# Row sums ahead of the last value sum, scaling between them, and GpSimd summing ten of sixteen blocks in the last three chunks

## The chip, the cores and the metric

The kernel is one program on one core of a Trainium2 chip. The metric is the time of one execution on the device in microseconds (us); less is better.

## What is computed

Two layers over 8 sequences of 256 tokens with 128 features (2048 tokens in all, float32). Each layer normalizes the tokens, computes an attention branch `s` and a feed-forward branch `g`, and gives `x + s * silu(g)`. The change lies in the last quarter of the second layer:

```python
# attention: 16 heads of 8, a softmax over 44 shifted keys (only 16 distinct shifts below 256)
for i, off in enumerate(OFFSETS):
    if off >= N: continue
    out = out + attn[..., i:i+1] * (v if off == 0 else shift(v, off))
s = gathered * sigmoid(x @ w_gate + b_gate) @ w_out + b_out
# feed-forward: soft mixture, 64 experts with 32 slots each (2048 slots)
C = softmax(logits, over the 64 experts, for each slot position)
Y = einsum('tznp,npH->tzH', C, Y_tilde)
x = x + s * silu(Y)
```

The harness gives the second layer the output of the first, and the biases and weights are drawn larger than in a fresh network.

## The kernel before

The program is written out by hand for each engine: every engine has its own list of instructions, and semaphores order them across engines. Nothing is scheduled by a tool. The last stage works on 8 chunks `c` of 256 tokens (`NC` = 8, `CH` = 256). For each chunk the 2048 slots lie as 16 blocks of 128 slots by 256 tokens in a buffer `E[k]`, `k = c % 2`: even chunks in `l_Z`, odd ones in `l_ew`.

For each chunk:

- TensorE forms the logits (`logits_b`, L1446 to L1449) and ScalarE takes their exponentials into `E[k]`, two blocks an instruction (L1186, semaphore `exb`).
- The sum over the 16 blocks is shared. GpSimd adds blocks 0 to 7 as a tree in `half_sums`: four with four (L1072, 1024 elements), two with two (L1074, 512), one with one (L1076, 256), and raises `sum2_ready`. VectorE adds blocks 8 to 15 with one reduction in `sums_b` (L1305) and raises `sum_ready`.
- TensorE's `denominators` adds both over the partitions (L1456 for GpSimd's part, L1458 for VectorE's). The second one raises `den_ready`.
- VectorE's `weigh` takes the reciprocal (L1309) and multiplies `E[k]` by it in four instructions (L1313). The last chunk is weighed in two halves of 128 tokens, with a reciprocal and four products each.
- TensorE's `outputs` multiplies by the experts' outputs (L1466; L1503 for the last chunk).

The attention's value sum runs between these steps. For each of the 16 shifts `t` GpSimd makes a product in `value_products` (L1083, `pv_prod`) into one of two buffers, and VectorE adds it to an accumulator in PSUM in `add_pv` (L1300, `pv_add`). GpSimd may start product `t` when sum `t - 2` is done. Two tables place this work: `PV_MADE` says how many products GpSimd makes after its half sums of a chunk, and `PV_ADDED` how many sums VectorE does ahead of and behind the weighing of a chunk. Products and sums get shorter with the shift: sums 12, 13, 14 and 15 have 1536, 1280, 1024 and 512 elements.

After sum 15, VectorE scales the accumulator by the softmax denominators (L1320, `att_ready`). SyncE then stores it to DRAM (L1027), waits until that has landed, and reads it back transposed in 8 transfers (L1030, `att_back`). VectorE multiplies it by the gate in two halves (L1340, `gated`), TensorE projects it (L1507, `proj`, four groups of four tiles), and VectorE multiplies by the feed-forward branch and adds to the residual (L1346 and L1349, four times). SyncE stores the output (L1033).

TensorE's last steps stand in this order: half of the outputs of chunk 6, the denominators of chunk 7, the other half of chunk 6, a matmul for the projection's bias (L1497, which waits for `att_ready`), the outputs of chunk 7 (L1503), the projection (L1507).

Of the kernel before, what the change touches and what calls it, by code (L numbers as in the profile page):

```python
# [13 lines left out]
ALU = mybir.AluOpType  # L14
ACT = mybir.ActivationFunctionType
AX = mybir.AxisListType
# [10 lines left out]
NPT = NP // P  # L27
# [19 lines left out]


PV_MADE = (1, 2, 2, 2, 2, 3, 4, 0)
PV_ADDED = ((0, 1), (1, 1), (1, 1), (1, 1), (1, 1), (1, 2), (2, 2), (0, 0))  # L50
ROWS_OF = (slice(0, 5), slice(5, NS))
RECIP_AT = 5

# [36 lines left out]
def build(nc, a, out):  # L90
    ctx = ExitStack()
    with ctx:
# [824 lines left out]
        def layer1_block():  # L917

            att_d = nc.dram_tensor("a1_att_d", [BATCH, HEADS, HD, SEQ], F32, kind="Internal").ap()
            with ExitStack() as c:  # L920
# [14 lines left out]
                q, kk = (qkT[:, j, :].rearrange("p (b n) -> p b n", b=BATCH) for j in range(2))  # L935
# [23 lines left out]
                E = (Z[:, :, :].rearrange("p k z -> p (k z)").rearrange("p (j q) -> p j q", j=NPT),  # L959
                     flat_ew[:, 0:NPT * CH].rearrange("p (j q) -> p j q", j=NPT))  # L960
                esum = flat_ew[:, NPT * CH:(NPT + 2) * CH].rearrange("p (k q) -> p k q", k=2)
# [3 lines left out]
                fours, twos, esum2 = room(0, 4), room(4, 2), room(6, 2)  # L965
# [45 lines left out]
                with nc.Block() as block:  # L1011
# [25 lines left out]
                    def _(pool):  # L1037
                        link = pool_chain.on(pool)
# [28 lines left out]
                        def half_sums(c, k):  # L1067

                            pool.wait_ge(exb, 8 * c + 4)
                            if c >= 2:  # L1070
                                pool.wait_ge(den_ready, c - 1)
                            nc.gpsimd.tensor_tensor(fours, E[k][:, 0:4, :], E[k][:, 4:8, :], ALU.add).then_inc(fours_ready, 1)  # L1072
                            pool.wait_ge(fours_ready, c + 1)
                            nc.gpsimd.tensor_tensor(twos, fours[:, 0:2, :], fours[:, 2:4, :], ALU.add).then_inc(twos_ready, 1)  # L1074
                            pool.wait_ge(twos_ready, c + 1)
                            nc.gpsimd.tensor_tensor(esum2[:, k, :], twos[:, 0, :], twos[:, 1, :], ALU.add).then_inc(sum2_ready, 1)  # L1076

                        def value_products(t, k):
# [18 lines left out]
                        for c in range(NC):  # L1097
                            half_sums(c, c % 2)
                            row_sum(c - 1) if 1 <= c <= 4 else None
                            for t in range(sum(PV_MADE[:c]), sum(PV_MADE[:c + 1])):  # L1100
                                value_products(t, t % 2)
# [114 lines left out]
                    def _(dve):  # L1216
                        link = dve_chain.on(dve)
# [75 lines left out]
                        def add_pv(t, k):  # L1293
                            dve.wait_ge(pv_prod, t + 1)
                            off = OFFS[t]
                            if t == 0:
                                nc.vector.tensor_copy(acc_all, prod[:, k, :, :]).then_inc(pv_add, 1)
                            else:
                                dve.wait_ge(pv_add, t)
                                nc.vector.tensor_tensor(acc_all[:, :, off:], acc_all[:, :, off:], prod[:, k, :, off:], ALU.add).then_inc(pv_add, 1)  # L1300

                        def sums_b(c, k):

                            dve.wait_ge(exb, 8 * c + 8)
                            nc.vector.tensor_reduce(esum[:, k, :], E[k][:, NPT // 2:, :].rearrange("p j q -> p q j"), AX.X, ALU.add).then_inc(sum_ready, 1)  # L1305

                        def weigh(c, k, cols_of=slice(0, CH)):
                            dve.wait_ge(den_ready, c + 1)
                            nc.vector.reciprocal(inv_p[:, cols_of], den_p[:, cols_of]).then_inc(inv_ready, 1)  # L1309
                            dve.wait_ge(inv_ready, c + 1 + cols_of.start // P)  # L1310
                            for n in range(4):
                                part = E[k][:, 4 * n:4 * n + 4, cols_of]
                                nc.vector.tensor_tensor(part, part, inv_p[:, cols_of].unsqueeze(1).broadcast_to([P, 4, cols_of.stop - cols_of.start]), ALU.mult).then_inc(ct, 1)  # L1313

                        added = 0
                        for c in range(NC):
                            before, after = PV_ADDED[c]
                            if c == NC - 1:
                                dve.wait_ge(pv_add, NO)
                                nc.vector.tensor_tensor(acc[:, :, :], acc_all, den.unsqueeze(1).broadcast_to([P, HD, SEQ]), ALU.mult).then_inc(att_ready, 1)  # L1320
                            sums_b(c, c % 2)
                            for t in range(added, added + before):
                                add_pv(t, t % 2)
                            if c < NC - 1:
                                weigh(c, c % 2)
                            else:
                                for t in range(TPB):
                                    weigh(c, c % 2, slice(t * P, (t + 1) * P))
                            for t in range(added + before, added + before + after):
                                add_pv(t, t % 2)  # L1330
                            added += before + after
                            if c == RECIP_AT:
                                dve.wait_ge(den_sum, 1)
                                link(nc.vector.reciprocal(den, den))
# [210 lines left out]
```

## Time and profile before

| | us |
|---|---|
| median of 3 runs (510.5 to 511.24) | 511.03 |
| the profiled execution | 508.2 |
| its span | 506.4 |
| GpSimd busy | 334.3 (66%) |
| VectorE busy | 404.9 (80%) |
| TensorE busy | 423.1 (84%) |

The span runs from the first to the last record on the engines. Every instant below is counted from the start of the span. A row of a timeline gives start, length, engine, line and operation, with the tiles written and read. VectorE's instructions overlap by some 0.09 us in the records, so the start of the next one is the better measure of how long one holds the engine.

### The profile page before, as it was taken

The page shows a single profiled execution, that of the slowest core. Times are in us where ns is not written, and L with a number is a line of the kernel's source. Part 1 is how long each engine was busy: PE and PEld are TensorE (multiplying, and loading weights), DVE is VectorE, ACT ScalarE, POOL GpSimd, SP SyncE. Part 2 cuts the span into 40 slices and gives each one's busy share as a digit, 9 for nine tenths or more (in the row PEclk, how much of TensorE's full clock was granted, in tenths as well). Part 3 has the DMA queues.
Part 4 walks back from the last instruction along what each step waited for, and adds up shares of the span by engine and source line. Part 5 has one row for each costly group of instructions (what it writes and reads, how often), then busy time and mean ns, then how long its engine had stood idle before and what let it go on. Part 6 is the DMA issues. An engine that isn't in the chain of part 4 may idle for free.

```text
span 506.4 us, 8488 instructions
## 1 busy us (share of the span) xinstructions
PE 423.1 (84%) x2802; PEld 325.3 (64%) x2810; DVE 404.9 (80%) x688; ACT 240.6 (48%) x535; POOL 334.3 (66%) x238
## 2 busy tenths in 40 slices
PE   3958998978645567999999995697979999998875
PEld 2947897966534433555555552472869999998775
DVE  6483777562678539999999995999769899899984
ACT  1155566538563165666666654652552233431700
POOL 5517665535773028999999999300478999998550
PEclk9966999999986699999999999887999999999988
DMA  7812232411111039900000000000000000000042
GB/s 222 265 61 82 83 86 69 69 38 50 50 51 30 0 114 219 246 3 0 0 0 0 0 1 0 2 7 6 1 1 0 2 1 0 0 2 0 12 157 83
DMA packets 26600, 25.48 MB, mean 50 GB/s; under 512 B 3539, under 2 KB 22483, under 8 KB 26182
## 3 DMA queue, kind: packets, MB, share of 16 engines
q1 hardware_dynamic: 24294, 20.39, 14.9%
q0 software_dynamic: 2272, 4.66, 3.7%
q8 instruction: 19, 0.31, 0.2%
q14 instruction: 15, 0.12, 0.1%
HBM read 18.27 MB, written 6.76 MB: 49 GB/s over the span
## 4 chain that ended last, share of the span: by engine, by line
POOL 23%; PE 18%; DVE 14%; issue 8%; ACT 1%; POOLq 0%; DVEq 0%
POOL l_Z L1051 11%; POOL l_Z L1047 9%; PE l_banks L1466 5%; DVE l_banks L1300 3%; PE l_banks L1446 2%; PE l_banks L1449 2%; DVE l_Z L1313 2%; PE l_banks L1447 2%; PE l_banks L1448 2%; DVE prod L1250 1%; PE l_banks L1503 1%; DVE l_banks L1309 1%; POOL prod L1083 1%; PE l_banks L1408 1%; DVE l_ew L1305 1%
## 5 line engine op out<-in xcount | busy, mean ns | idle before, releaser
L1378 PE MATMUL l_banks<-l_Z,l_xs 128*128 128x512 f32 x128 | 63.2, 616 | 7.2 <-POOL l_Z L1051 6.9
L1047 POOL TENSOR_TENSOR l_Z<-l_Z,l_am 128x1024 f32<-128x1024 f32 x32 | 61.2, 1913 | 5.4 <-DVE g_ffn L1223 4.9
L1083 POOL TENSOR_TENSOR prod<-sc,l_v 128x2048 f32<-128x2048 f32 (+15 forms) x16 | 59.8, 3763 | 5.7 <-ACT sc L1197 3.1
L323 POOL DMA_INDIRECT l_xg<-l_x_d,l_source x39 | 38.0, 974 | 37.1 <-PE l_lg L453 17.3
L1051 POOL TENSOR_TENSOR l_Z<-l_Z,l_sr 128x1024 f32<-128x1024 f32 x32 | 61.3, 1917 | 1.5 <-DVE l_sr L1229 1.5
L462 PE MATMUL l_lg<-l_xT,l_wj 128*128 128x128 f32 x312 | 44.6, 288 | 5.0 <-DVE l_fu L767 3.5
L1446 PE MATMUL l_banks<-xhl,ph 128*128 128x256 f32 (+1 forms) x128 | 47.4, 370 | 0.4 <-ACT l_ew L1186 0.4
L1132 ACT ACTIVATE l_Z<-l_Z 128x1024 f32<-128x1024 f32 x32 | 33.9, 1060 | 26.5 <-POOL l_Z L1047 26.5
L462 PEld LDWEIGHTS l_lg<-l_xT,l_wj 128*128 128x128 f32 x312 | 39.3, 198 | 9.4 <-DVE l_wj L773 6.5
L1366 PE MATMUL l_banks<-ph,l_xth 128*128 128x512 f32 x64 | 42.9, 670 | 2.6 <-DVE g_ffn L1223 2.6
L1125 ACT ACTIVATE l_Z<-l_banks 128x1024 f32<-128x1024 f32 x32 | 32.7, 1023 | 21.1 <-PE l_banks L1369 21.1
L1378 PEld LDWEIGHTS l_banks<-l_Z,l_xs 128*128 128x128 f32 x128 | 21.7, 189 | 31.7 <-issue 20.1
L1227 DVE TENSOR_REDUCE l_sr<-l_Z 128x32 f32<-128x1024 f32 x32 | 38.7, 1210 | 2.5 <-ACT l_Z L1132 2.5
L1220 DVE TENSOR_REDUCE l_am<-l_Z 128x32 f32<-128x1024 f32 x32 | 37.9, 1186 | 2.4 <-ACT l_Z L1125 2.2
L1223 DVE TENSOR_REDUCE g_ffn<-l_banks 128x1024 f32 (+1 forms) x32 | 38.8, 1212 | 0.0
L773 DVE COPY l_wj<-qkT 128x512 f32 x39 | 21.3, 547 | 21.7 <-PE l_lg L462 18.1
L1449 PE MATMUL l_banks<-l_bT,rows 128*128 128x256 bf16 (+1 forms) x128 | 36.2, 283 | 0.0
L1447 PE MATMUL l_banks<-xhl,ph 128*128 128x256 f32 (+1 forms) x128 | 36.0, 281 | 0.0
L1448 PE MATMUL l_banks<-xhl,pl 128*128 128x256 f32 (+1 forms) x128 | 35.7, 279 | 0.0
L1072 POOL TENSOR_TENSOR l_ew<-l_Z 128x1024 f32<-128x1024 f32 x4 | 10.7, 2665 | 37.3 <-ACT l_Z L1186 37.3
L1466 PE MATMUL l_banks<-s_att,l_Z 128*128 128x128 f32 x256 | 32.1, 289 | 3.2 <-DVE l_Z L1313 3.2
L1466 PEld LDWEIGHTS l_banks<-s_att,l_Z 128*128 128x128 f32 x256 | 31.8, 206 | 3.8 <-issue 3.6
(309 smaller groups left out, 1136.4 us busy)
## 6 DMA issues: line engine op xcount, KB each, us to landing
l_y_d<-l_yo SPq DMA_DIRECT2D x39, 64.0 KB, 1.5
x_res<-in_x SPq DMA_DIRECT2D x4, 256.0 KB, 3.5
qkT<-in_gating SPq DMA_DIRECT2D x1, 1024.0 KB, 7.7
qkT<-in_up SPq DMA_DIRECT2D x1, 1024.0 KB, 10.0
l_x_d<-xn SPq DMA_DIRECT2D x4, 256.0 KB, 5.9
prod<-in_phiT SPq DMA_DIRECT2D x1, 1024.0 KB, 4.8
a_v_d<-prod SPq DMA_DIRECT2D x1, 1024.0 KB, 3.9
l_v<-a_v_d SPq DMA_DIRECT2D x8, 128.0 KB, 4.9
```

Of the source, the lines that this page charges most:

```text
L462: last = nc.tensor.matmul(gu(j)[:, n * P:(n + 1) * P], wj[:, j % 2, n * P:(n + 1) * P], xT[:, j % 2, :], start=True, stop=True)
L1047: nc.gpsimd.tensor_tensor(zhalf(v), zhalf(v), over_slots(am, v), ALU.subtract).then_inc(zs, 1)
L1051: nc.gpsimd.tensor_tensor(zhalf(v), zhalf(v), over_slots(sr, v), ALU.mult).then_inc(dn, 1)
L1083: nc.gpsimd.tensor_tensor(prod[:, k, :, off:], sc[:, t:t + 1, off:].broadcast_to([P, HD, SEQ - off]), vv[:, :, 0:SEQ - off], ALU.mult).the ...
L1223: nc.vector.tensor_reduce(bh, lg_half(v).rearrange("p (n s) -> p s n", s=SLOTS), AX.X, ALU.max).then_inc(mx, 1)
L1366: nc.tensor.matmul(lg[:, n, :], xth[:, k, :], ph[:, sl], start=True, stop=False)
L1378: last = nc.tensor.matmul(acc_p[:, n, :], xs[:, k, :], Z[:, k, n * BANK:(n + 1) * BANK], start=False, stop=True, skip_group_check=True)
L1446: nc.tensor.matmul(dst, ph[:, sl], xh[:, tokens], start=True, stop=False)
L1447: nc.tensor.matmul(dst, ph[:, sl], xl[:, tokens], start=False, stop=False)
L1448: nc.tensor.matmul(dst, pl[:, sl], xh[:, tokens], start=False, stop=False)
L1449: last = nc.tensor.matmul(dst, rows[:, sl], bt, start=False, stop=True)
L1466: last = nc.tensor.matmul(y_p[:, t * D:(t + 1) * D], E[k][:, jj, t * P:(t + 1) * P], Y[:, jj, :], start=jj == 0, stop=jj == NPT - 1)
```

## The change

It does three things.

- In chunks 5, 6 and 7 GpSimd adds a further instruction to its half sums: blocks 8 and 9 are added to the pair `twos` ahead of the last addition. VectorE's reduction then covers six blocks (10 to 15) in place of eight.
- In chunk 7 the reduction (`sums_b`) stands ahead of the scaling.
- The last value sum, number 15, moves from the end of chunk 6 into chunk 7, behind the reduction and ahead of the scaling.

```diff
-PV_ADDED = ((0, 1), (1, 1), (1, 1), (1, 1), (1, 1), (1, 2), (2, 2), (0, 0))
+PV_ADDED = ((0, 1), (1, 1), (1, 1), (1, 1), (1, 1), (1, 2), (2, 1), (1, 0))
+POOL_BLOCKS = (8, 8, 8, 8, 8, 10, 10, 10)
...
                             pool.wait_ge(twos_ready, c + 1)
+                            if POOL_BLOCKS[c] > 8:
+                                pool.wait_ge(exb, 8 * c + 5)
+                                link(nc.gpsimd.tensor_tensor(twos, twos, E[k][:, 8:10, :], ALU.add))
                             nc.gpsimd.tensor_tensor(esum2[:, k, :], twos[:, 0, :], twos[:, 1, :], ALU.add).then_inc(sum2_ready, 1)
...
-                            nc.vector.tensor_reduce(esum[:, k, :], E[k][:, NPT // 2:, :].rearrange("p j q -> p q j"), AX.X, ALU.add).then_inc(sum_ready, 1)
+                            nc.vector.tensor_reduce(esum[:, k, :], E[k][:, POOL_BLOCKS[c]:, :].rearrange("p j q -> p q j"), AX.X, ALU.add).then_inc(sum_ready, 1)
...
                             before, after = PV_ADDED[c]
+                            sums_b(c, c % 2)
+                            for t in range(added, added + before):
+                                add_pv(t, t % 2)
                             if c == NC - 1:
                                 dve.wait_ge(pv_add, NO)
                                 nc.vector.tensor_tensor(acc[:, :, :], acc_all, den.unsqueeze(1).broadcast_to([P, HD, SEQ]), ALU.mult).then_inc(att_ready, 1)
-                            sums_b(c, c % 2)
-                            for t in range(added, added + before):
-                                add_pv(t, t % 2)
                             if c < NC - 1:
                                 weigh(c, c % 2)
```

VectorE's list from the weighing of chunk 6 to the first half of chunk 7's weighing, before (`l_Z` is chunk 6, `l_ew` chunk 7; 128x8x128 is value sum 14, 128x8x64 is value sum 15, `qkT` is what the scaling writes):

```order
L1313 TENSOR_TENSOR l_Z<-l_Z,l_banks 128x1024 x4
L1300 TENSOR_TENSOR l_banks<-l_banks,prod 128x8x128
L1300 TENSOR_TENSOR l_banks<-l_banks,prod 128x8x64
L1320 TENSOR_TENSOR qkT<-l_banks,l_m 128x2048
L1305 TENSOR_REDUCE l_ew<-l_ew 128x256
L1309 RECIPROCAL l_banks<-l_banks 128x128
L1313 TENSOR_TENSOR l_ew<-l_ew,l_banks 128x4x128 x4
```

The same place in the changed program (its lines are numbered four to seven higher):

```order
L1317 TENSOR_TENSOR l_Z<-l_Z,l_banks 128x1024 x4
L1304 TENSOR_TENSOR l_banks<-l_banks,prod 128x8x128
L1309 TENSOR_REDUCE l_ew<-l_ew 128x256
L1304 TENSOR_TENSOR l_banks<-l_banks,prod 128x8x64
L1327 TENSOR_TENSOR qkT<-l_banks,l_m 128x2048
L1313 RECIPROCAL l_banks<-l_banks 128x128
L1317 TENSOR_TENSOR l_ew<-l_ew,l_banks 128x4x128 x4
```

The reduction has moved ahead of value sum 15 and of the scaling; the number of VectorE's instructions is the same.

GpSimd's list from the half sums of chunk 6 to those of chunk 7, before (four, two, one, then the products of shifts 12 to 15, then the half sums of chunk 7):

```order
L1072 TENSOR_TENSOR l_ew<-l_Z 128x1024
L1074 TENSOR_TENSOR l_ew<-l_ew 128x512
L1076 TENSOR_TENSOR l_ew<-l_ew 128x256
L1083 TENSOR_TENSOR prod<-sc,l_v 128x8x192
L1083 TENSOR_TENSOR prod<-sc,l_v 128x8x160
L1083 TENSOR_TENSOR prod<-sc,l_v 128x8x128
L1083 TENSOR_TENSOR prod<-sc,l_v 128x8x64
L1072 TENSOR_TENSOR l_ew<-l_ew 128x1024
L1074 TENSOR_TENSOR l_ew<-l_ew 128x512
L1076 TENSOR_TENSOR l_ew<-l_ew 128x256
```

The same place in the changed program:

```order
L1073 TENSOR_TENSOR l_ew<-l_Z 128x1024
L1075 TENSOR_TENSOR l_ew<-l_ew 128x512
L1079 TENSOR_TENSOR l_ew<-l_ew,l_Z 128x512
L1080 TENSOR_TENSOR l_ew<-l_ew 128x256
L1087 TENSOR_TENSOR prod<-sc,l_v 128x8x192
L1087 TENSOR_TENSOR prod<-sc,l_v 128x8x160
L1087 TENSOR_TENSOR prod<-sc,l_v 128x8x128
L1087 TENSOR_TENSOR prod<-sc,l_v 128x8x64
L1073 TENSOR_TENSOR l_ew<-l_ew 128x1024
L1075 TENSOR_TENSOR l_ew<-l_ew 128x512
L1079 TENSOR_TENSOR l_ew<-l_ew 128x512
L1080 TENSOR_TENSOR l_ew<-l_ew 128x256
```

One instruction of 512 elements (L1079) has come into each set of half sums, ahead of the products that follow it on the same engine. Chunk 5 has the same addition ahead of its three products.

## Rows read from the trace of the kernel before

**Rows 1.** Chain that ended last, from 466 us (start, us, what)

```profile
466.09 1.77 DVE l_banks L1300
...
477.75 2.29 DVE qkT L1320
480.04 3.58 DVE l_ew L1305
...
483.67 1.22 PE l_banks L1458 x2
484.88 4.43 PE l_banks L1466 x32
489.31 0.86 PE l_banks L1497 x2
490.17 7.14 PE l_banks L1503 x64
497.32 0.91 PE l_banks L1507 x8
```

**Rows 2.** VectorE's timeline of chunks 6 and 7 and the tail

```profile
462.46 3.72 DVE L1305 TENSOR_REDUCE l_ew<-l_Z 128x256 f32<-128x2048 f32 x1
...
469.36 1.76 DVE L1309 RECIPROCAL l_banks<-l_banks 128x256 f32<-128x256 f32 x1
...
475.69 1.22 DVE L1300 TENSOR_TENSOR l_banks<-l_banks,prod 128x1024 f32<-128x1024 f32 x1
...
484.92 0.97 DVE L1309 RECIPROCAL l_banks<-l_banks 128x128 f32<-128x128 f32 x1 [1.31 <-PE l_banks L1458]
...
491.71 2.35 DVE L1340 TENSOR_TENSOR prod<-prod,xnT 128x1024 f32<-128x1024 f32 x2
498.32 0.69 DVE L1346 TENSOR_TENSOR prod<-l_banks,g_ffn 128x512 f32<-128x512 f32 x1 [4.25 <-PE l_banks L1507]
```

**Rows 3.** Who waited for whom from 420 us (total, times, longest)

```profile
PE l_banks L1458 <- DVE l_ew L1305: 6.7, 2, 5.0
```

**Rows 4.** GpSimd's timeline of chunks 5 to 7

```profile
443.00 4.14 POOL L1083 TENSOR_TENSOR prod<-sc,l_v 128x1856 f32<-128x1856 f32 x1
...
457.29 1.27 POOL L1074 TENSOR_TENSOR l_ew<-l_ew 128x512 f32<-128x512 f32 x1
458.64 0.73 POOL L1076 TENSOR_TENSOR l_ew<-l_ew 128x256 f32<-128x256 f32 x1
459.33 3.46 POOL L1083 TENSOR_TENSOR prod<-sc,l_v 128x1536 f32<-128x1536 f32 x1
462.74 2.91 POOL L1083 TENSOR_TENSOR prod<-sc,l_v 128x1280 f32<-128x1280 f32 x1
...
468.00 2.42 POOL L1083 TENSOR_TENSOR prod<-sc,l_v 128x1024 f32<-128x1024 f32 x1 [2.35 <-DVE l_banks L1300]
```

**Rows 5.** VectorE's groups by shape (busy, mean ns of one)

```profile
L1305 DVE TENSOR_REDUCE l_ew<-l_ew 128x256 f32<-128x2048 f32 x4 | 14.9, 3737 | 0.0
L723 DVE TENSOR_REDUCE l_pos<-l_where 128x32 f32<-128x256 f32 x1 | 0.4, 419 | 0.0
```

**Rows 6.** SyncE's queue: the attention's store, and its eight reads

```profile
480.07 0.33 SPq L1027 DMA_DIRECT2D a_att_d<-qkT  x1
483.93 3.65 SPq L1030 DMA_DIRECT2D prod<-a_att_d  x8
```

**Rows 7.** Stretches: PE, PEld, DVE, ACT, POOL busy, PEclk, DMA share, GB/s

```profile
485.00:486.00 1.00, 1.00 (x7) 1.00 (x7) 0.97 (x2) 0.00 (x0) 1.00 (x1) 0.50 0.84 241
488.00:489.00 1.00, 1.00 (x11) 1.00 (x11) 1.00 (x2) 0.00 (x0) 0.37 (x1) 1.00 0.79 246
489.00:490.00 1.00, 1.00 (x5) 0.53 (x5) 0.96 (x3) 0.38 (x1) 0.00 (x0) 1.00 0.05 17
```

**Rows 8.** GpSimd's first half sum, beside VectorE's L1291

```profile
360.99 3.48 POOL L1072 TENSOR_TENSOR l_ew<-l_Z 128x1024 f32<-128x1024 f32 x1 [35.20 <-ACT l_Z L1186]
...
374.29 2.36 POOL L1072 TENSOR_TENSOR l_ew<-l_ew 128x1024 f32<-128x1024 f32 x1
```

## The prediction, made before the run

> **What bounds the kernel now.** I read the page's busy times first (they stand in the table above). No engine is full; the busiest, TensorE, has 84%. So the average decides nothing, and the stretch that the change touches must be read by its own chain. Next I read the chain that ended last, from 466 us on. It stays on VectorE for a long stretch: sum 12 at 466.09, the scaling at 477.75, the reduction of chunk 7 at 480.04. Then it passes to TensorE at 483.67: denominators, the second half of chunk 6's outputs, the bias matmul, chunk 7's outputs to 497.31, and the first projection group to 498.23 [rows 1]. Behind that, VectorE's tail starts at 498.32 [rows 2] and everything to the end of the span (8.1 us) follows from it.
>
> Third, the waits. TensorE waits twice for the reduction, 6.7 us in all, and 5.0 us of it ahead of chunk 7's denominators [rows 3]. It has nothing else to do there. VectorE is the busy one, and of what it does ahead of that hand-over, the scaling and sum 15 aren't needed by TensorE's denominators. VectorE's timeline shows where the other users of its results stand [rows 2], GpSimd's where products and half sums end [rows 4], and SyncE's queue when the attention travels [rows 6].
>
> **The change part by part.** Times are from the start of the span. "Step" is from one start to the next.
>
> *GpSimd's extra addition, three times.* It has 512 elements, as L1074 has, and waits as that does. L1074 starts at 457.29 and the next at 458.64: 1.35 us a time [rows 4]. Lower bound 1.27, the bare length. Upper bound: once the 1024-element addition took 3.48 in place of 2.36 us [rows 8], a factor of 1.47, which would make 1.35 into 1.98. I take 1.35, since the rows in this stretch run at the short length. Blocks 8 and 9 have long been written when it starts, so its wait costs nothing. Queued behind it are the products:
> - Chunk 5: product 9 ends at 443.00 + 1.35 + 4.14 = 448.49, where VectorE began sum 9 right behind its full reduction. VectorE's shorter reduction ends 0.9 earlier and then waits for the product. So the reduction's gain in chunk 5 buys nothing; with VectorE's old start of that sum some 0.07 ahead of 448.49, it is 0.07 late.
> - Chunk 6: two additions are now ahead, 2.70 us. Product 12 ends at 459.33 + 2.70 + 3.46 = 465.49 and product 13 at 462.74 + 2.70 + 2.91 = 468.35.
> - Chunk 7: GpSimd sat idle for 2.35 us ahead of product 14, waiting for sum 12 [rows 4]. That wait takes up most of the first 2.70 us, so the half sums of chunk 7 come 0.35 late by them and 1.35 by their own addition. They end about 478, and VectorE's part comes later than that. Hidden.
>
> *VectorE's reduction over six blocks.* It holds VectorE 3.63 us (462.46 to 466.09 [rows 1, 2]), and its mean length is 3.74 [rows 5]. A reduction of 256 elements in adjacent places takes 0.42 [rows 5]. With a start-up of some 0.15 (an estimate from these two rows and others like them), 3.59 over 2048 is 1.75 ns an element here, and 0.27 over 256 is 1.05 ns there. What I can't see is whether the dearer part goes with the elements read or with the 256 results. If with the elements, a quarter less saves 512 x 1.75 ns = 0.90 us; if with the results, 512 x 1.05 ns = 0.54 us. I take 0.88, nearly the first: this reduction is the one that steps over memory.
>
> The page "VectorE: DVE Perf Modes" of the Trainium skill (the perf-mode tier table) gives the reduction one element a cycle, which would save the 0.54 of the second case. "SBUF — State Buffer" (Door 1, the note on cachelines) says that each access that crosses to a new 16-byte line pays a penalty, which is a price per element read and gives the first case. The row of 3.74 us for 2048 elements contradicts the first page and agrees with the second. By the first page the gain summed up below would be 0.35 us smaller.
>
> *Chunk 6 on VectorE.* The reduction starts at 462.46 + 0.07 = 462.53 and the next step at 465.28. Sum 12 waits for product 12 and starts at 465.51, where it was 466.09. Sum 13 was ready at about 467.9; now it waits for product 13 until 468.37, and the reciprocal follows at 469.80, where it was 469.36: VectorE is 0.44 late. So here the gain of 0.81 on the reduction (465.37 against 466.18) goes to TensorE's denominators of chunk 6 alone; TensorE reaches the end of chunk 7's logits that much earlier, and waits there for the weighing or for GpSimd's half sums. VectorE's weighing of chunk 6 and sum 14 come 0.44 late, sum 14 at 476.13.
>
> *The new order in chunk 7.* Sum 14 holds VectorE 1.13. The reduction runs from 477.27 to 480.13 (it ended at 483.62). So TensorE's denominators start at 480.20, not 483.67: 3.47 us earlier. Sum 15 starts at 480.05 and ends at 480.76, the scaling at 480.80 and ends at 483.09, against 480.04: the attention leaves 3.05 us later. The reciprocal of chunk 7 starts at 483.01, where it was 484.92, so the weighing is done 1.9 us earlier, at 489.8. TensorE's denominators are ready long before, so the wait of 1.31 us that stood there [rows 2] is gone.
>
> *The three chains that meet at the tail.*
> - TensorE: it takes the same steps as in [rows 1], 3.47 us earlier: chunk 6's second half to 485.84, the bias matmul (its `att_ready` is there since 483.1), chunk 7's outputs from 486.70 to 493.84. Their weights come from 484.7 on (the first half) and by 489.8 (the second, needed from 490.3): no wait. The first projection group would be out at 494.75.
> - The attention: store issued at 480.07, reads at 483.93 [rows 6]. The DMA share is 0.79 up to 489.0 and 0.05 in the microsecond after [rows 7], so the last read landed between 489.1 and 489.6: 9.1 to 9.5 us after the scaling's end. VectorE came for it only at 491.71 [rows 2], so 2.1 us of it lay hidden. Now it is there at 492.2 to 492.6, and VectorE, free at 489.8, waits. The gate's two products take 2.35 us and end at 494.8.
> - VectorE's tail needs both. It starts at 494.9 to 495.1, where it was 498.32. The rest is as before.
>
> The sum: 498.32 - 495.0 = 3.3 us. The span goes from 506.4 to about 503.1. The profiled execution itself was 508.2 us, 1.8 above its span and 2.8 below the median of the runs. I take the difference over to the median: 511.03 - 3.3 = 507.7 us, 0.65% less. A measurement of this kernel can tell about 0.2% (1.0 us) from no change.
>
> *TensorE's clock.* It fell during the 5.0 us wait: the granted clock is 0.50 (1.2 GHz) from 485 to 486 and 1.00 again from 488 [rows 7]. Now the wait is about 2.4 us, so it may stay high. That could give TensorE's chain up to (1.22 - 0.6) + (4.43 - 3.6) = 1.4 us, with the warm lengths being half of what 64 such matmuls take in the 7.14 us of L1503 [rows 1] and an estimate for the denominators. It buys nothing, because the attention's chain then ends last, at 494.8.
>
> **The rivals.**
> - *The forecast*, both chains end within 0.3 us of each other: 507.7, its own range 507.2 to 508.4. Chance 0.60.
> - *The reduction's dear part goes with its results.* Chunks 5 and 6 are bound by products and don't notice; chunk 7's reduction ends 0.35 later, and both chains with it: gain 2.95, 508.1. For it: nothing but that a quarter less input has no row. Against it: the short cheap reduction with 32 results [rows 5]. Chance 0.14. This is what the Trainium skill's page on VectorE gives.
> - *GpSimd's additions are dearer, or the attention's way is longer.* At 1.98 us an addition, product 13 is 1.26 later, and everything behind it: gain 2.0, 509.0. The same from a way through DRAM that takes 10.6 us. For it: VectorE now leans on GpSimd twice and on the DMA once, with no slack. Against it: all later additions of 1024 took 2.4 us. Chance 0.14.
> - *No change that can be measured.* The reads of the attention land some 2.5 us later than I count, and VectorE's gate waits for them: 510.3. Chance 0.06.
> - *Slower.* The attention now leaves 3.05 us later and nothing covers it any longer. It decides when the way from the scaling's end to the last read takes more than 12.8 us (the tail's old start, 498.32, less the gate's 2.35 and a hand-over is 495.9, and the scaling ends at 483.1), where the rows show 9.1 to 9.5: at 14.5 the tail would start 1.7 later than before, 512.7. What could do it is that the reads meet other work than they did, but nothing else uses the DMA then. Chance 0.06.
>
> **How the numbers follow.** The predicted time is that of the likeliest. The range leaves out the two last cases and reaches from a gain of 4.1 (a saving as great as the 0.90 and reads that land early, with the warm clock) to the third case with 0.9 us more: 506.9 to 509.9. Faster by over 0.2%: 0.60 + 0.14 + 0.14 = 0.88. Within: 0.06. Slower: 0.06.
>
> **What the profile of the changed kernel would show.** The reductions of chunks 5 to 7 at 2.8 us (3.2 in the second case). The new addition at 1.3 us, three times. VectorE waiting for GpSimd's products ahead of sums 9, 12 and 13, about 1 us each at 9 and 13, and a little at 12. TensorE's wait ahead of chunk 7's denominators down from 5.0 to about 2.4 us. VectorE waiting 2 to 3 us ahead of the gate (L1344) for the DMA, which it didn't before. The tail's first product about 3.3 us earlier, and no wait in front of it longer than some tenths. If the gate starts later than 493.5, or the addition takes over 1.6 us, the prediction is wrong.

## The result: 506.46 us against 510.5, and the profile after

The changed kernel took 506.46 us (median of 7 runs, 505.59 to 507.11); the kernel before, run beside it, 510.5 us (median of 7, 508.16 to 511.32). The ratio is 0.9926 with a 95% interval of 0.9903 to 0.9949: 3.8 us less, between 2.6 and 5.0. The forecast of 507.7 has the right sign and its gain of 3.3 us lies in that interval, but the time lies below the range of 506.9 to 509.9.

The profiled execution took 507.11 us, with a span of 505.4. That is only 1.0 under the span before, and its stretch of chunks 5 to 7 starts 1.42 us later (446.18 where it was 444.76). That delay arose ahead of everything that was changed, so instants can't be compared as they stand. In what follows I compare the **stage**: from the start of chunk 5's reduction (L1305 before, L1309 after) to the first product of the tail (L1346 before, L1350 after). Before it took 498.32 - 444.76 = 53.56 us, after 497.24 - 446.18 = 51.06: 2.50 less.

VectorE's timeline of the changed kernel, from chunk 5's reduction to the tail, to be read against [rows 2]:

```profile
446.18 2.86 DVE L1309 TENSOR_REDUCE l_ew<-l_ew 128x256 f32<-128x1536 f32 x1
449.96 2.10 DVE L1304 TENSOR_TENSOR l_banks<-l_banks,prod 128x1856 f32<-128x1856 f32 x1 [0.92 <-POOL prod L1087]
...
464.00 2.86 DVE L1309 TENSOR_REDUCE l_ew<-l_Z 128x256 f32<-128x1536 f32 x1
466.94 1.77 DVE L1304 TENSOR_TENSOR l_banks<-l_banks,prod 128x1536 f32<-128x1536 f32 x1
469.82 1.50 DVE L1304 TENSOR_TENSOR l_banks<-l_banks,prod 128x1280 f32<-128x1280 f32 x1 [1.11 <-POOL prod L1087]
...
478.68 2.79 DVE L1309 TENSOR_REDUCE l_ew<-l_ew 128x256 f32<-128x1536 f32 x1
481.38 0.69 DVE L1304 TENSOR_TENSOR l_banks<-l_banks,prod 128x512 f32<-128x512 f32 x1
482.11 2.29 DVE L1327 TENSOR_TENSOR qkT<-l_banks,l_m 128x2048 f32<-128x2048 f32 x1
484.31 0.95 DVE L1313 RECIPROCAL l_banks<-l_banks 128x128 f32<-128x128 f32 x1
...
494.70 2.36 DVE L1344 TENSOR_TENSOR prod<-prod,xnT 128x1024 f32<-128x1024 f32 x2 [3.52 <-DMA prod<-a_att_d]
497.24 0.69 DVE L1350 TENSOR_TENSOR prod<-l_banks,g_ffn 128x512 f32<-128x512 f32 x1 [0.18 <-PE l_banks L1511]
```

The three shorter reductions stand there with 2.8 to 2.9 us. Behind the first of them VectorE waits 0.92 us for GpSimd's product, and ahead of the sum with 1280 elements 1.11 us, as worked out. The scaling ends at 484.40, after the reduction. And the gate (L1344) has a wait of 3.52 us in front of it, for the DMA: before there was none.

GpSimd's half sums of chunk 6 in the changed kernel, against [rows 4]:

```profile
457.61 2.38 POOL L1073 TENSOR_TENSOR l_ew<-l_Z 128x1024 f32<-128x1024 f32 x1
460.07 1.27 POOL L1075 TENSOR_TENSOR l_ew<-l_ew 128x512 f32<-128x512 f32 x1
461.41 1.27 POOL L1079 TENSOR_TENSOR l_ew<-l_ew,l_Z 128x512 f32<-128x512 f32 x1
462.77 0.72 POOL L1080 TENSOR_TENSOR l_ew<-l_ew 128x256 f32<-128x256 f32 x1
```

The new addition takes 1.27 us and 1.36 with its hand-over (461.41 to 462.77).

TensorE's timeline of the kernel before, from chunk 7's second denominators:

```profile
483.67 1.22 PE L1458 MATMUL l_banks<-l_ew,same_slot 128*128 128x256 f32 x2 [5.04 <-DVE l_ew L1305]
484.68 4.63 PE L1466 MATMUL l_banks<-s_att,l_Z 128*128 128x128 f32 x32
```

and its last steps in the changed kernel:

```profile
479.40 0.67 PE L1460 MATMUL l_banks<-l_ew,same_slot 128*128 128x256 f32 x2 [0.54 <-POOL l_ew L1080]
481.52 0.70 PE L1462 MATMUL l_banks<-l_ew,same_slot 128*128 128x256 f32 x2 [1.45 <-DVE l_ew L1309]
482.06 3.73 PE L1470 MATMUL l_banks<-s_att,l_Z 128*128 128x128 f32 x32
485.63 1.02 PE L1501 MATMUL l_banks<-l_ew,l_first_row 128*128 128x512 f32 x2
486.49 7.31 PE L1507 MATMUL l_banks<-s_att,l_ew 128*128 128x128 f32 x64
495.97 3.84 PE L1511 MATMUL l_banks<-l_ew,prod 128*128 128x128 f32 x32 [2.18 <-DVE prod L1344]
```

TensorE waits 1.45 us for the reduction where it waited 5.04. Its second denominators take 0.70 us, not 1.22, and the second half of chunk 6's outputs 3.73, not 4.63. The granted clock says why. Before, it read 0.50 (1.2 GHz) from 483.6 to 486; in the changed kernel it reads 1.00 (2.4 GHz) in every stretch from 480 to 487, also through these outputs (the number ahead of the last two is the clock):

```profile
482.00:483.00 1.00, 1.00 (x11) 0.97 (x10) 0.96 (x2) 0.00 (x0) 0.91 (x1) 1.00 0.00 0
```

Chunk 7's outputs are done at 493.80, and then TensorE stands idle for 2.18 us until the gate's first half is there. That wait is new, and it says which chain ends last now.

The chain that ended last says the same (start, us, what):

```profile
482.11 2.30 DVE qkT L1327
484.41 0.02 issue
484.43 3.84 DMA a_att_d<-qkT
...
488.65 0.69 SPq L1031
...
491.75 2.92 DMA prod<-a_att_d
494.67 0.02 issue
494.70 1.24 DVE prod L1344
495.93 0.04 issue
495.97 1.17 PE l_banks L1511 x8
```

The scaling, the store, the eight reads, the gate, the projection: TensorE's outputs are no longer on it. The row at 488.65 is the issue of the second read, which took 0.69 us; six of the other seven took 0.43. SyncE's queue (start, time to issue):

```profile
484.43 0.33 SPq L1028 DMA_DIRECT2D a_att_d<-qkT  x1
488.28 3.91 SPq L1031 DMA_DIRECT2D prod<-a_att_d  x8
```

The store takes as long as it did (3.85 us to the first read), but from the scaling's end to the gate 10.30 us pass, where I had counted 9.1 to 9.5.

### The profile page after: what moved, and what is told of

Same layout as the page of the kernel before. It is cut to its first block, busy times and chain, and to the rows that moved or that the text cites. A ratio compares the mean times of both kernels' runs of the same rounds, so it can differ in the third digit from the quotient of the medians.

```text
span 505.4 us, 8502 instructions
## 1 busy us (share of the span) xinstructions
PE 426.3 (84%) x2810; PEld 328.4 (65%) x2810; DVE 402.8 (80%) x688; ACT 240.5 (48%) x535; POOL 337.6 (67%) x241
## 4 chain that ended last, share of the span: by engine, by line
POOL 29%; PE 15%; DVE 9%; issue 7%; DMA 1%; ACT 1%; SPq 1%; POOLq 0%; DVEq 0%
POOL l_Z L1052 11%; POOL l_Z L1048 9%; PE l_banks L1470 5%; POOL prod L1087 4%; PE l_banks L1450 2%; PE l_banks L1453 2%; PE l_banks L1451 2%; PE l_banks L1452 2%; DVE prod L1254 1%; POOL l_ew L1073 1%; DVE l_Z L1317 1%; PE l_banks L1412 1%; POOL l_ew L1075 1%; DMA a_att_d<-qkT 1%; PE l_banks L1433 1%
## 5 line engine op out<-in xcount | busy, mean ns | idle before, releaser
L1073 POOL TENSOR_TENSOR l_ew<-l_Z 128x1024 f32<-128x1024 f32 x4 | 10.6, 2662 | 37.4 <-ACT l_Z L1190 37.4
L1304 DVE TENSOR_TENSOR l_banks<-l_banks,prod 128x2040 f32<-128x2040 f32 (+14 forms) x15 | 29.1, 1943 | 7.6 <-POOL prod L1087 7.4
```

## The experiments

All programs were compared by the stage in their profile and by their times. Offsets below are from the start of chunk 5's reduction. "Way" is from the end of the scaling to the start of the gate; in the kernels with the old order it holds no wait for the DMA and is no measure of it. There the landing of the last read tells it. In the first profile of the kernel before that read was issued at 487.15 and landed 2.43 us later, at 489.58, which is 9.5 us behind the scaling's end (480.04); in the second profile it was 9.5 too, and with the blocks only 9.75.

| kernel | chunk 7's reduction ends | scaling ends | way | stage | median, runs | ratio, 95% interval |
|---|---|---|---|---|---|---|
| before, first profile | 38.85 | 35.28 | | 53.56 | 510.5, 7 | |
| before again | 38.86 | 35.29 | | 53.59 | 509.31, 12 | 0.9989, 0.9970 to 1.0009 |
| changed, first profile | 35.29 | 38.22 | 10.30 | 51.06 | 506.46, 7 | 0.9926, 0.9903 to 0.9949 |
| changed again | 35.25 | 38.19 | 10.11 | 50.85 | 506.27, 12 | 0.9938, 0.9915 to 0.9960 |
| order only | 35.77 | 38.70 | 9.92 | 51.17 | 507.01, 12 | 0.9950, 0.9934 to 0.9965 |
| blocks only | 38.40 | 35.71 | | 53.37 | 509.63, 12 | 1.0001, 0.9982 to 1.0020 |
| two queues | 35.28 | 38.22 | 9.59 | 50.35 | 505.19, 6 | 0.9908, 0.9876 to 0.9939 |
| blocks in chunk 7 only | 34.92 | 37.85 | 9.84 | 50.24 | 506.88, 12 | 0.9933, 0.9907 to 0.9960 |
| both of these | 34.91 | 37.84 | 9.61 | 50.00 | 506.54, 6 | 0.9922, 0.9891 to 0.9952 |
| busy front | 35.25 | 38.18 | 9.63 | 50.36 | 507.96, 12 | 0.9946, 0.9924 to 0.9968 |
| changed, half the reads | 35.26 | 38.20 | 7.87 | 48.61 | 506.0, 1 | |
| before, half the reads | 38.89 | 35.31 | | 53.60 | 510.8, 1 | |
| twelve blocks in chunk 7 | 34.06 | 36.99 | 9.95 | 49.49 | 505.83, 6 | 0.9922, 0.9901 to 0.9942 |
| twelve and two queues | 34.04 | 36.98 | 9.60 | 49.13 | 504.16, 6 | 0.9896, 0.9877 to 0.9915 |

The kernel before, in the runs beside these, had medians of 510.5 (7 runs, beside the first profile of the changed kernel), 509.74 (35 runs; before again, changed again, order only, blocks only), 509.63 (23 runs; the next four) and 510.12 (11 runs; the last four). Each row has one profile. With the old order the stage repeats well: 53.56, 53.59 and 53.60. With the new one it is known to about 0.7 us only: the changed kernel and the one with the busy front, which is the same program there, give 51.06, 50.85 and 50.36.

### The same two kernels again

No edit. For the kernel before:

> The kernel before, unchanged, against itself. Theory (the change works in its last stage alone, and runs of one kernel differ by when TensorE's clock is granted in the first layer): ratio 1.000, and its profile differs from the earlier one of the same kernel by one or two steps of 0.5 to 1.5 us at places where the granted clock is low in the one and high in the other, with the last stage alike (tail 53.6 us behind the start of chunk 5's reduction). Rival (the medians of a kernel are fixed, and the extra gain beyond the last stage belongs to the changed program): ratio 1.000 and no such steps.

The stage repeats within 0.03 us (53.56 and 53.59). Its 35 companion runs go from 507.86 to 512.53 though, and the two profiles differ by 1.79 us at chunk 5's start (444.76 and 446.55). Going back through VectorE's instructions, 1.31 us of that come in one step, in the planning of the first layer. TensorE's rows there, first profile of the kernel before:

```profile
19.01 2.91 PE L383 MATMUL l_acc<-sc 128*128 128x128 f32 x12
21.71 1.70 PE L383 MATMUL l_acc<-cols,sc 128*128 128x1 f32 x12
...
23.36 0.68 PE L392 MATMUL l_acc<-l_chosen,l_ones 128*128 128x128 bf16 x15
```

and in the second profile of the same program:

```profile
19.29 2.91 PE L383 MATMUL l_acc<-sc 128*128 128x128 f32 x12
21.99 2.56 PE L383 MATMUL l_acc<-cols,sc 128*128 128x1 f32 x12
...
24.54 1.07 PE L392 MATMUL l_acc<-l_chosen,l_ones 128*128 128x128 bf16 x15
```

The same 15 matmuls take 0.68 us in one and 1.07 in the other, the 12 in front of them 1.70 and 2.56, and those ahead of that are alike. The lengths look like TensorE's clock rising at 22 us in one run and some 5 us later in the other. That is not shown: the granted clock of the stretches reads 0.93 to 1.00 there in both, so the half of the expectation that looked for a low and a high granted clock failed. Of twelve other profiles of this study, two (two queues; twelve and two queues) have the early rise.

For the changed kernel:

> The changed kernel again. Theory: its last stage, from the start of chunk 5's reduction to the first product of the tail, again takes 51.1 us in place of 53.6 (2.5 less), and the ratio of the times is whatever the first layer's clock adds, between 0.992 and 0.996. The attention's way from the scaling's end to the last read is 10.3 us, of which I had counted 9.3. Rival: the stage saves 2.5 and the whole saves 3.8 or more every time, because the changed program is faster in front of chunk 5 too.

The stage took 50.85 us, the way 10.11. The ratio of the times is 0.9938, which on 509.74 us is 3.2 us (2.0 to 4.3), where 3.3 was forecast. The stage alone gives 2.5 and 2.7 us. This interval holds both, and the first comparison's, which begins at 2.6, holds the second, so no gain in front of chunk 5 is shown.

### The two halves of the change

Only the order:

```diff
-POOL_BLOCKS = (8, 8, 8, 8, 8, 10, 10, 10)
+POOL_BLOCKS = (8, 8, 8, 8, 8, 8, 8, 8)
```

> Only the new order in chunk 7 (GpSimd keeps 8 blocks everywhere). Theory: most of the gain. Chunk 7's reduction ends at 480.5 on the old clock of times, TensorE's denominators follow at 480.6, the scaling ends at 483.5, the last read lands 10.3 later at 493.8, and the tail starts at 496.3: 2.0 us of the stage. Rival (the reduction's length decides): under 1 us, since TensorE then still waits for a long reduction.

The stage took 51.17 us, 2.4 less than before where 2.0 was expected, and the ratio is 0.9950: 2.5 us (1.8 to 3.4). The wait ahead of the second denominators was 1.96 us:

```profile
483.02 0.70 PE L1462 MATMUL l_banks<-l_ew,same_slot 128*128 128x256 f32 x2 [1.96 <-DVE l_ew L1309]
```

Only the blocks: the new `POOL_BLOCKS` with the old `PV_ADDED`, and the reduction behind the scaling again:

```diff
-                            sums_b(c, c % 2)
-                            for t in range(added, added + before):
-                                add_pv(t, t % 2)
                             if c == NC - 1:
                                 dve.wait_ge(pv_add, NO)
...
+                            sums_b(c, c % 2)
+                            for t in range(added, added + before):
+                                add_pv(t, t % 2)
```

> Only GpSimd's ten blocks in chunks 5 to 7, with the old order. Theory: the products 12 and 13 come late, VectorE is 0.44 us late at chunk 7's reduction, which is 0.9 shorter and ends 0.4 to 0.5 earlier: TensorE's chain ends last as before, the gain is 0.4 us, and TensorE still waits 4.6 us and finds its clock low. Rival (the shorter reductions bring the gain): 1.5 us or more.

The stage took 53.37 us, 0.2 less, and the times are the same (1.0001). TensorE waits 4.6 us and is then slow:

```profile
485.52 1.21 PE L1462 MATMUL l_banks<-l_ew,same_slot 128*128 128x256 f32 x2 [4.58 <-DVE l_ew L1309]
486.53 4.91 PE L1470 MATMUL l_banks<-s_att,l_Z 128*128 128x128 f32 x32
```

The reduction ends 0.45 us earlier (38.40, not 38.85), as expected; of that 0.2 arrive, because the outputs behind it took 4.91 us against 4.63 in the kernel before. The granted clock was 0.50 there too, from 486 to 488. So the order makes the gain. With it, the blocks bring 0.5 us at the end of the reduction (35.29 against 35.77) and at the scaling's; in the stage the spread of the way (9.6 to 10.3 us) hides how much of it arrives.

### Is the attention's way what ends last?

Half of the eight reads left out, in the changed kernel and in the one before (sequences 4 to 7 then get wrong attention):

```diff
-                        for b in range(BATCH):
+                        for b in range(BATCH // 2):
                             sp.dma_start(attT[:, b, :], att_d[b].rearrange("h d n -> (h d) n")).then_inc(att_back, 16)
...
-                        dve.wait_ge(att_back, 16 * BATCH)
+                        dve.wait_ge(att_back, 16 * (BATCH // 2))
```

> The changed kernel with the first four of the attention's eight reads alone; the other four are left out, so the attention of sequences 4 to 7 isn't the right one. Theory (in the changed kernel the attention's way ends last, with TensorE's chain 1.5 to 2.2 us behind it): the way from the scaling's end to the gate falls to about 8 us, VectorE's gate no longer ends last, and the stage from chunk 5's reduction to the tail takes 48.7 to 49.0 us, bounded by TensorE's chunk 7 outputs. Rival (the DMA's part is not what holds the tail): 50.4 to 51.0 as now.

> The kernel before with the same four of the eight reads left out. Theory: it came for the reads 2 us after they had landed, so the stage takes 53.5 to 53.6 us as it did. Rival: 1 us or more less, as in the changed kernel.

The changed kernel's stage fell to 48.61 us and the way to 7.87; the kernel before stayed at 53.60. In the changed one TensorE goes from chunk 7's outputs into the projection without a wait:

```profile
487.83 7.31 PE L1507 MATMUL l_banks<-s_att,l_ew 128*128 128x128 f32 x64
494.97 3.20 PE L1511 MATMUL l_banks<-l_ew,prod 128*128 128x128 f32 x27
```

This settles it, with one profile of each: in the changed kernel TensorE's chain could have the tail start at 48.6, and the attention's way holds it 2.2 and 2.5 us longer in the changed kernel's two profiles (1.8 in the kernel with the busy front, below, whose stage is the same program). In the kernel before the same reads cost nothing.

Four reads on ScalarE's queue:

```diff
-                        for b in range(BATCH):
+                        for b in range(0, BATCH, 2):
                             sp.dma_start(attT[:, b, :], att_d[b].rearrange("h d n -> (h d) n")).then_inc(att_back, 16)
...
                         for c in (NC - 2, NC - 1):
+                            if c == NC - 1:
+                                act.wait_ge(att_stored, 16)
+                                for b in range(1, BATCH, 2):
+                                    nc.scalar.dma_start(attT[:, b, :], att_d[b].rearrange("h d n -> (h d) n")).then_inc(att_back, 16)
                             act.wait_ge(yb_ready, c + 3)
```

> The changed kernel, with four of the attention's eight reads issued from ScalarE's queue and four from SyncE's, all behind the store. Theory (in the changed kernel the attention's way through DRAM ends last, and half of its second part is the 3.9 us in which eight reads are issued one behind the other): the way from the scaling's end to the last read falls from 10.2 to about 8.5 us, the gate starts 1.7 earlier, and the stage from chunk 5's reduction to the tail's first product takes 49.2 to 49.6 us in place of 51.0, bounded then by TensorE's chunk 7 outputs. Rival (the way is bound by the transfers themselves, which have 0.8 of the DMA engines already): no shorter way, stage 51.0.

The issue of the reads fell from 3.9 to 1.8 us, but the reads then took up to 4.2 us to land, where it had been 2.9 (this view has the four on SyncE's queue and the four on ScalarE's):

```profile
DMA to landing us min/median/max: 2.1/3.1/4.2
```

The way was 9.59 us. With one queue behind the new order the table has six profiles, from 9.63 to 10.30 us with a mean of 9.96, and the three with two queues have 9.59 to 9.61, so two queues save 0.4 us by the means, and not 1.7. The stage, 50.35, lies between the expected 49.2 to 49.6 and the rival's 51.0, and no lower than the 50.36 of the kernel with the busy front, which has one queue. The issue took 2.1 us less and the reads took up to 1.3 us longer to land, which fits a way bound mostly by the transfers and not by their issue.

Blocks in chunk 7 alone, and that with two queues:

```diff
-POOL_BLOCKS = (8, 8, 8, 8, 8, 10, 10, 10)
+POOL_BLOCKS = (8, 8, 8, 8, 8, 8, 8, 10)
```

> The changed kernel with ten blocks for GpSimd in chunk 7 alone. Theory: chunk 5's and 6's extra additions bought nothing and cost VectorE 0.44 us of waiting for product 13, so the scaling ends 0.44 earlier and the stage takes 50.5 us in place of 51.0; the times are 0.4 us under those of the changed kernel. Rival (chunk 6's earlier denominators matter, since TensorE is then ahead for chunk 7): the stage takes 51.3 or more.

> Reads on two queues and ten blocks in chunk 7 alone. Theory: the two add up as far as TensorE's chain lets them: stage 48.8 to 49.2 us, 2.0 under the changed kernel. Rival: no more than the better of the two, since one chain takes over from the other.

The scaling ended at 37.85, 0.35 earlier than in the changed kernel (38.2), against the 0.44 that the additions of chunks 5 and 6 were said to cost. The stages are 50.24 and 50.00, where I expected 50.5 and 48.8 to 49.2. The second is a miss by 0.8 or more: it rested on the 1.7 us that two queues were to save. The medians (506.88 and 506.54) don't show any gain over the changed kernel, and can't: their intervals are 5 to 6 parts in a thousand wide.

Twelve blocks for GpSimd in chunk 7 alone, with one queue and with two:

```diff
-POOL_BLOCKS = (8, 8, 8, 8, 8, 10, 10, 10)
+POOL_BLOCKS = (8, 8, 8, 8, 8, 8, 8, 12)
...
-                            if POOL_BLOCKS[c] > 8:
-                                pool.wait_ge(exb, 8 * c + 5)
-                                link(nc.gpsimd.tensor_tensor(twos, twos, E[k][:, 8:10, :], ALU.add))
+                            for j in range(8, POOL_BLOCKS[c], 2):
+                                pool.wait_ge(exb, 8 * c + j // 2 + 1)
+                                link(nc.gpsimd.tensor_tensor(twos, twos, E[k][:, j:j + 2, :], ALU.add))
```

> The changed order with 12 blocks for GpSimd in chunk 7 alone (two additions more than in the kernel before), 8 in all others. Theory: chunk 7's reduction of four blocks takes 1.9 us in place of 2.8 and ends 0.9 earlier, GpSimd's half sums end just in time, the scaling ends at 36.9 us behind chunk 5's reduction in place of 37.85, and the stage takes 49.3 to 49.9 us. Rival (GpSimd's half sums now end last in front of TensorE's denominators and VectorE's reduction gives nothing more): the scaling is 0.9 earlier all the same, so the stage would fall too; what would not fit is a stage of 50.2 or more.

> The same with the reads on two queues. Theory: the two queues bring 0.2 to 0.4 us more at most, since the way was 9.6 us with them and 9.6 to 10.3 without: stage 49.0 to 49.3, and the median about 1.5 us under the changed kernel's. Rival: the medians are too far spread by the first layer for this to show, and it is no faster than the changed kernel.

The reduction of four blocks took 1.98 us, and TensorE now waits a little for GpSimd's part and no longer for VectorE's:

```profile
478.26 1.98 DVE L1309 TENSOR_REDUCE l_ew<-l_ew 128x256 f32<-128x1024 f32 x1
```

```profile
480.46 0.67 PE L1460 MATMUL l_banks<-l_ew,same_slot 128*128 128x256 f32 x2 [0.84 <-POOL l_ew L1080]
480.97 0.59 PE L1462 MATMUL l_banks<-l_ew,same_slot 128*128 128x256 f32 x2
```

The scaling ends at 37.0 and the stages are 49.49 and 49.13, both as expected. With two queues the median is 504.16 us (6 runs), the lowest of the study, at a ratio of 0.9896 (0.9877 to 0.9915). The stage is 1.9 us under the changed kernel's first; the medians are 2.3 apart.

### Does TensorE's idleness in front make the spread?

```diff
                         pe.wait_ge(consts, 1)
+                        for n in range(16):
+                            nc.tensor.transpose(mo[:, 3, 0:P], ident[:, :], ident[:, :])
                         turn(0)
```

> The changed kernel with 16 more transposes of the identity on TensorE at its start, 1.6 to 6 us, whose result nothing reads, in place of idleness. Theory (runs of one kernel differ in front by where TensorE's clock rises in the planning stretch behind 19 us, early in one profile of six): the clock is up before that stretch, the 15 counting matmuls take 0.7 us and not 1.07, VectorE's planning is 1.3 us earlier as in the first profile of the kernel before, and the median is 1 to 2 us under the changed kernel's. Rival (the spread has another cause, or the clock falls again over the matmuls with 8 columns): the planning stretch as in the other profiles, and the same median.

The rows of the planning stretch are those of the late rise:

```profile
1.59 3.68 PE L365 MATMUL l_lg<-ident 128*128 128x128 f32 x16 [1.59 <-POOL ident L270]
...
21.79 2.56 PE L386 MATMUL l_acc<-cols,sc 128*128 128x1 f32 x12
...
24.34 1.07 PE L395 MATMUL l_acc<-l_chosen,l_ones 128*128 128x128 bf16 x15
```

and the median, 507.96 us, is no lower than the changed kernel's, where 1 to 2 us less were expected. So these 16 transposes don't bring the early rows. One profile alone couldn't say it, since 11 of 14 have the late ones, but the 12 runs show no gain. What decides in a run whether the matmuls are early or late stays open.

## Why the prediction was wrong, and what of it held

**The step that failed** is "I take the difference over to the median: 511.03 - 3.3 = 507.7 us". 511.03 was the median of three runs of a kernel whose runs go from 507.86 to 512.53. Beside the changed kernel, over the seven runs that include these three, its median was 510.5, and over the next 35 it was 509.74: the start was 0.5 to 1.3 us too high. The range was made from bounds on the gain alone, and the uncertainty of the start had no term in it. The sign stood in the same paragraph: the profiled execution took 508.2 us, 2.8 below that median, nearly the width of the range that I then gave (3.0). With 510.5 as the start the same bounds would have run from 506.4 to 509.4, which holds 506.46.

**The gain was sized less well than it looks.** The medians give 3.8 and 3.2 us, and over both comparisons together (42 and 19 runs) 509.88 and 506.35, a difference of 3.5; 3.3 was forecast. But the mechanism of the forecast works in the stage alone, and there the changed kernel's two profiles gain 2.5 and 2.7. The forecast had the stage 0.6 to 0.8 too short, by the attention's way (below). That 3.3 lies so near the medians is in part luck, since their intervals (2.6 to 5.0 and 2.0 to 4.3) can't tell it from 2.7.

Point by point, with offsets from chunk 5's reduction:

- *GpSimd's addition*: 1.35 forecast, 1.36 measured. Products 9 and 13 late, and VectorE's waits of 0.92 and 1.11 us: right. That the shorter reductions of chunks 5 and 6 buy nothing: right, as the kernel with blocks in chunk 7 alone has its scaling 0.35 us earlier (0.44 forecast).
- *The reduction over six blocks*: 2.8 forecast, 2.79 to 2.87 measured, and 1.98 over four blocks. From 2048 to 1536 to 1024 elements it falls by 0.9 each time, with 256 results each time, so the price goes with the elements read; the rival that put it with the results (3.2 us) is out. This agrees with the note on cachelines in the Trainium skill's "SBUF — State Buffer" (Door 1) and not with the one element a cycle of its "VectorE: DVE Perf Modes" (the perf-mode tier table), by which 512 elements would be worth about 0.54 us, an estimate. That the steps of 1 KB are what makes an element dear is argued and not shown: no run has this reduction over adjacent elements.
- *The new order*: the reduction's end was forecast at 480.13 - 444.76 = 35.4 and came at 35.3, the scaling's at 38.3 and came at 38.2.
- *TensorE's chain*: forecast 3.47 us earlier at the old clock, with up to 1.4 more if the clock stayed high. It stayed high, which the kernel with half the reads shows: its tail starts at 48.6, and 494.75 - 444.76 - 1.4 is 48.6. The wait was 1.45 us and not about 2.4. The 2.4 is what 5.0 - 3.47 gives with TensorE 0.8 earlier by chunk 6's sums, but that lead went in waiting for GpSimd's half sums of chunk 7 (0.54 us): they end about 478 by the prediction's own reckoning, 33.2 behind chunk 5's reduction, and TensorE's first denominators started at 33.2, where they had started at 33.3 before. So the wait fell by what the reduction gained, 5.04 - 3.6.
- *The attention's way*: the term of the sum that was mis-sized. I counted 9.1 to 9.5 us from [rows 6, 7], where the DMA share gives out, and the sum used 9.4 (494.8 - 2.35 - 483.09). The semaphore of the last read tells it better: 9.5 in both profiles of the kernel before and 9.75 with the blocks only. Behind the new order it took 9.6 to 10.3, and 10.30 and 10.11 in the changed kernel. So the chains don't end within 0.3 us of each other: the attention's ends last by 1.8 to 2.5, of which 1.4 is the clock that stayed high, and the stage gains 2.5 to 3.2 us (51.06, 50.85, and 50.36 in the kernel with the busy front, which has the same stage), not 3.3. A part of the longer way can be placed. In four of the six one-queue profiles with the new order the issue of the second read took longer, 0.53 to 0.90 us (0.69 and 0.78 in the changed kernel), where it took 0.43 in the other two and in the kernel before; in the kernel with the busy front the store took 0.3 us more instead (4.17 to the first read, not 3.85). The rest is in the landings: the slowest read landed 2.2 to 2.9 us behind its issue, against 2.4 to 2.6. What causes either stays open.
- *The tail's own condition*: the sum let the tail start behind TensorE's old chain and the gate's two products. It left out that the first projection group needs the gate's first half. In the changed kernel that group ended at 497.14 (495.97 and 1.17) and the second product at 497.06, so it cost 0.1 us; had the group been longer, it would have been a further term.
- *The sign set for being wrong*: the gate was not to start later than 493.5. It started 48.52 behind chunk 5's reduction, which is 493.28 on the old times, so this sign didn't come. It watched the stage, and the forecast failed by the number that the gain was taken from.
- *The rivals*: none came true. The case of a longer way for the attention was the right place to look: it asked for 10.6 us where 9.6 to 10.3 came, and ate 0.1 to 0.8 us of the stage's gain. GpSimd's price stayed at its short length.

Between the stage's 2.5 to 3.2 us and the medians' 3.2 and 3.8 no difference is shown, since their intervals start at 2.0 and 2.6; that there is none isn't shown either.

## What to carry to other kernels

An instruction that another engine doesn't wait for goes behind the one it does wait for; that move alone gave 2.4 of the stage's gain. It stops paying where the delayed result's own way takes over, so follow that way to its last consumer first: here a transfer that had been hidden by 2 us became the last to end, and further gains have to shorten its path. Twelve blocks in chunk 7, which let it start 1.2 us earlier, took the stage to 49.49 us; issuing it from two queues saved 0.4. And before a difference is turned into a time, ask how wide the runs of the kernel before are: three runs put its median 1.3 us above that of 35, and the range allowed only 0.8 us below the forecast.

## What the runs showed of the hardware that I had not expected

- A reduction that steps over 1 KB from element to element costs 1.7 to 1.8 ns for each further element read (3.74 us for 2048, 2.84 for 1536, 1.98 for 1024), though one of adjacent elements has 256 in 0.42 us, its start-up included.
- Eight reads of 128 KB issued from two queues in 1.8 us landed only some 0.4 us sooner than from one queue in 3.9, since each then took up to 4.2 us.
- After an idleness of 1.45 us, and of 1.96, TensorE's granted clock still read 1.00 and 32 matmuls took 3.73 us; after 4.6 and 5.0 it read 0.50 for more than 2 us and they took 4.9 and 4.6.
- The same first-layer matmuls in the same program took 0.68 us in one run and 1.07 in another, and this was not to be seen in the granted clock of the stretch.
